# Eight search pieces of the second head group done at the end of the key stage

## The diff under test

The first eight search pieces of group 1 (chunks 0 and 1, four heads each) are taken out of the spread over the first group's tiles. TensorE does them in the key stage, in banks 4 to 7, two behind pair 23, two behind pair 24 and four behind pair 25 of group 0's search; ScalarE copies them to `best` and `seen_words`, four in each of its last two rounds, ahead of `take_row`. The other 44 pieces are spread over the same tiles. The dummy matmuls (`keep_busy`) behind pairs 23 to 25 go, and six are put ahead of `turn_row`. The join of the early pieces runs at tiles 1 and 2.

```diff
+EARLY = 2 * REP
 def ring(u, i):
-    return (i - SEEKS) if u == 0 else (u - 1) * (SEEKS + 1) + i + 1
+    return (i - SEEKS) if u == 0 else (u - 1) * (SEEKS + 1) + i + 1 - EARLY
...
-    for i in range(SEEKS):
-        slots.setdefault(first + i * (last - first + 1) // SEEKS, []).append(i)
+    begun = EARLY if u == 1 else 0
+    for i in range(begun, SEEKS):
+        slots.setdefault(first + (i - begun) * (last - first + 1) // (SEEKS - begun), []).append(i)
...
+    def early_bank(self, i):
+        return self.banks[:, 4 + i % 4, :]
+
+    def seek_early(self, pe, i):
+        c, r = PIECES[1][i]
+        pe.matmul(self.early_bank(i), self.q_seek[:, r // 2, 1, r % 2 * P:(r % 2 + 1) * P],
+                  self.k[1][:, 1, c * CHUNK:(c + 1) * CHUNK], start=True, stop=True).then_inc(self.s_early, 1)
+
+    def copy_early(self, act, i):
+        r, place = PIECES[1][i][1], COPIED_CHUNKS[1].index(PIECES[1][i][0])
+        act.wait_ge(self.s_early, i + 1)
+        act.activation(self.best[:, r, :] if place == 0 else self.seen[:, place - 1, r, :], self.early_bank(i), ACT.Copy
+                       ).then_inc(self.s_copied, 1)
...
+            def seek_early(step):
+                if step == 0:
+                    pe.wait_ge(s_spare_out, 16)
+                    pe.wait_ge(s_terms, ITEMS - 1)
+                if step == 1:
+                    pe.wait_ge(s_terms, ITEMS)
+                for i in ((0, 1), (2, 3), (4, 5, 6, 7))[step]:
+                    if i >= 4:
+                        pe.wait_ge(shared.s_copied, i - 3)
+                    shared.seek_early(pe, i)
...
                     seek_pair(p)
-                    if p >= 23:
-                        pe.wait_ge(s_terms, ITEMS - 1)
-                        keep_busy(pe, shared.banks[:, 4 + 2 * (ITEMS % 2), :], 5 if p < PAIRS - 1 else 8)
+                    if p >= PAIRS - 3:
+                        seek_early(p - PAIRS + 3)
+            pe.wait_ge(shared.s_taken, pair_taken(PAIRS - 2))
+            keep_busy(pe, spare_ps, 6)
             shared.turn_row(pe, 0)
-            keep_busy(pe, shared.banks[:, 4 + 2 * (ITEMS % 2), :], 3)
+            keep_busy(pe, spare_ps, 3)
...
+                if n >= ITEMS - 1:
+                    act.wait_ge(s_lo, ITEMS - 3 if n == ITEMS - 1 else ITEMS - 2)
+                    for i in range(4 * (n - ITEMS + 1), 4 * (n - ITEMS + 2)):
+                        shared.copy_early(act, i)
             shared.take_row(act, 0)
...
             def joins(n):
                 for u in range(1, GROUPS):
                     for half in range(2):
+                        if u == 1 and n == 1 + half:
+                            shared.join(dve, u, EARLY - 1, half)
```

More of the change, by code:

```diff
@@ L155 @@
 COPIED_CHUNKS = [[]] + [[c for c in range(CHUNKS - 1) if not near_chunk(c)]] * (GROUPS - 1)
-FIRST_SEEK = [{min(i for i, (c, _) in enumerate(PIECES[u]) if c * CHUNK // LOAD == l): l for l in range(LOADS)}
-              for u in range(GROUPS)]
+FIRST_SEEK = [None] + [{min(i for i, (c, _) in enumerate(PIECES[u]) if c * CHUNK // LOAD == l): l for l in range(LOADS)}
+              for u in range(1, GROUPS)]
 def joined_heads(u, c):
@@ L266, in __init__ @@
         self.s_seek = sem("s_seek")
+        self.s_early = sem("s_early")
         self.s_out = [sem(f"s_out{i}") for i in range(PARTS)]
@@ L300, in wait_bank @@
         elif before > 0:
-            v, j = divmod(before - 1, SEEKS + 1)
+            v, j = divmod(before - 1 + EARLY, SEEKS + 1)
             self.wait_read(pe, v + 1, j)
```

## What the kernel has to compute

```python
Q = (q @ Wq).reshape(Bq, Mq, H, D).transpose(0, 2, 1, 3)
K = (kv @ Wk).reshape(Bq, Nk, HKV, D).transpose(0, 2, 1, 3)
V = (kv @ Wv).reshape(Bq, Nk, HKV, D).transpose(0, 2, 1, 3)
Q = _apply_rope(Q, cos_q, sin_q)
K = _apply_rope(K, cos_k, sin_k)
scores = jnp.einsum('bhqd,bhkd->bhqk', Q, K) * scale + rel_pos_bias[:, rel][None]
attn = jax.nn.softmax(jnp.where(m, scores, -1000000000.0), axis=-1)
x = x + jnp.einsum('bhqk,bhkd->bhqd', attn, V).transpose(0, 2, 1, 3).reshape(Bq, Mq, H * D) @ Wo
x = x + jnp.tanh(_layernorm(x) @ weight @ aux_weight1 @ aux_weight2 + bias)
```

## The kernel as it stood

| what | value |
| --- | --- |
| busy share of the span: TensorE, VectorE, ScalarE, GpSimd | 90%, 81%, 65%, 64% |
| spans of the 8 cores | 339.5 to 348.4 us |
| key stage ends, first attention matmul | 119.18 us |
| 111 to 119.2 us (8.2): TensorE, VectorE, ScalarE busy | 7.12, 6.43, 1.75 us |
| 119.2 to 130 us (10.8): TensorE, VectorE, ScalarE busy | 10.20, 6.20, 8.81 us |
| 130 to 166 us (36): TensorE, VectorE, ScalarE busy | 35.32, 35.20, 30.90 us |
| 166 to 176 us (10): TensorE, VectorE, ScalarE busy | 6.52, 8.74, 4.67 us |
| granted TensorE clock, 111 to 176 us | 1.00 |

### Profiler output for the unedited kernel

How to read it: one execution, slowest core, us unless ns; L and a number is a source line. 1 busy time by engine, 2 the same in 40 slices (tenths; PEclk the granted TensorE clock), 3 DMA queues, 4 the chain that set the end, 5 groups by cost and what they waited for, 6 DMA issues and landing times. The chain is left out here.

```text
span 348.4 us, 8545 instructions; the slowest of 8 cores (339.5 to 348.4 us)
## 1 busy us (share of the span) xinstructions
PE 311.8 (90%) x3418; PEld 196.4 (56%) x3418; DVE 282.6 (81%) x412; ACT 227.1 (65%) x400; POOL 223.9 (64%) x198
## 2 busy tenths in 40 slices
PE   1958999999999899999699899979988897999994
PEld 0844655655544656556366556646645565677783
DVE  3568688979899659999949989985998998689753
ACT  4455664456442399987489797659968665667754
POOL 2018797988888546776635487754557585679740
PEclk9998988889889999999999999999999999999999
DMA  6865598999966684593210059410006200000000
GB/s 159 256 187 179 119 219 180 210 290 243 222 232 169 166 179 123 99 266 85 64 22 2 3 103 262 109 45 19 3 2 149 98 2 2 2 3 2 2 4 8
DMA packets 22791, 39.06 MB, mean 112 GB/s; under 512 B 3200, under 2 KB 14336, under 8 KB 22688
## 3 DMA queue, kind: packets, MB, share of 16 engines
q1 hardware_dynamic: 22752, 38.52, 43.5%
HBM read 28.13 MB, written 5.15 MB: 96 GB/s over the span
## 5 line engine op out<-in xcount | busy, mean ns | idle before, releaser
L1393 POOL TENSOR_TENSOR prob_lo<-prob 128x512 bf16<-128x512 f32 x121 | 142.1, 1186 | 77.6 <-ACT prob L1247 76.7
L1247 ACT ACTIVATE prob<-banks 128x512 f32<-128x512 f32 x204 | 123.7, 623 | 45.9 <-PE banks L1159 29.2
L1169 PE MATMUL banks<-values,prob 128*128 128x64 f16 x816 | 95.3, 193 | 1.0 <-DVE prob_lo L1304 0.9
L1171 PE MATMUL banks<-values,prob 128*128 128x65 f16 x816 | 95.8, 195 | 0.0
L1173 PE MATMUL banks<-values,prob_lo 128*128 128x65 f16 x816 | 95.1, 192 | 0.0
L1304 DVE TENSOR_TENSOR prob_lo<-prob 128x512 bf16<-128x512 f32 x83 | 74.3, 898 | 21.9 <-ACT prob L1247 21.7
L1169 PEld LDWEIGHTS banks<-values,prob 128*128 128x128 bf16 x816 | 77.2, 97 | 26.3 <-DVE prob_lo L1304 2.4
L1171 PEld LDWEIGHTS banks<-values,prob 128*128 128x128 bf16 x816 | 76.3, 98 | 22.8
L1154 PE MATMUL banks<-q_hihi,k_slot 128*128 128x512 f16 x204 | 77.2, 378 | 0.5 <-PEq L407 0.5
L1159 PE MATMUL banks<-q_low,k_slot 128*128 128x512 f16 x204 | 77.3, 379 | 0.0
L1173 PEld LDWEIGHTS banks<-values,prob_lo 128*128 128x128 bf16 x816 | 76.7, 99 | 0.0
(11 more groups left out here) (135 smaller groups left out, 365.8 us busy)
## 6 DMA issues: line engine op xcount, KB each, us to landing
table_words<-bias_scr SPq DMA_DIRECT2D x16, 512.0 KB, 8.7
tables<-in_cs_k SPq DMA_DIRECT2D x10, 512.0 KB, 7.1
ctxT<-in_ctxT SPq DMA_DIRECT2D x6, 512.0 KB, 9.1
k_scr<-k_slot SPq DMA_DIRECT2D x12, 256.0 KB, 5.0
k_slot<-k_scr SPq DMA_DIRECT2D x24, 128.0 KB, 3.9
k_slot<-k_scr SPq DMA_DIRECT2D x12, 256.0 KB, 5.0
k_slot<-k_slot SPq DMA_DIRECT2D x12, 128.0 KB, 4.2
k_slot<-k_slot SPq DMA_DIRECT2D x24, 64.0 KB, 5.2
```

Source lines behind the costliest of these rows:

```text
L1169: pe.matmul(o_ps[:, r, 0:D], prob_hi[:, n % P_BUFS, rows, 1], values[:, t, u, 0:D], start=(place == 0 and r == 0), stop=False, skip_group_ ...
L1171: pe.matmul(o_ps[:, r, :], prob_hi[:, n % P_BUFS, rows, 1], values[:, t, u, D:VCOLS], start=False, stop=False, skip_group_check=True)
L1247: act.activation(prob[:, n % P_BUFS, :], s_ps[:, n % S_BUFS, :], ACT.Exp, scale=1.0 / SCALE).then_inc(s_exp, 1)
L1393: pool.tensor_tensor(prob_lo[:, n % P_BUFS, :], prob[:, n % P_BUFS, :], prob_hi[:, n % P_BUFS, :, 1], ALU.subtract).then_inc(s_plo, 1)
```

## Forecast, written ahead of the run

A short TensorE, VectorE, ScalarE chain bounds attention's start; TensorE and VectorE are nearly full in the first group's tiles. Late start +5.5, matmuls -1.8, joins -1.0 sum to +2.7 us: 352.8 us, range 348.5 to 357.

## Timing with the edit

Change in run time: +0.81%.

The changed kernel takes 353.82 us (median of 11 runs, 352.8 to 355.31), the kernel before 350.92 us (10 runs beside them): a ratio of 1.0081, 95% interval 1.0058 to 1.0103. That is 2.9 us slower. Some executions run slower, at a lower granted clock; the medians are over all runs and the ratios over the faster ones alone, so the two need not agree exactly.

The account below looks back on a forecast made before the run.

Parts of the forecast that it names:

- TensorE waits for a transfer in front of the last two searched pairs: End of key stage: TensorE waits until about 117.2 between pairs 23 and 24; pair 24 moves from 113.10 to about 117.7.
- the eight copies as what starts attention late: End of key stage: ScalarE's eight copies, 5.3 us, precede the row's copy, moving it from 118.02 to near 123.5.
- TensorE's eight matmuls: First group's tiles: eight search matmuls, spaced 0.22 us, go from TensorE, busy 35.3 of 36 us; gain 1.8 us.
- the hole at the end of the group: Before group 1: one chunk's two VectorE joins, about 2 us, move to attention's start and may shorten it about 1 us.
- The strongest way to the other side: Hole of 166 to 176 us closes wholly (3.5 us), transfer lands two microseconds earlier on the last core: about 348.5 us.

## Looking back

### Why the prediction was right, and which steps of it were not

The time was forecast at 352.8 us, 2.7 above the profiled 350.13, and came to 353.82, 2.9 above the 350.92 beside it. The sum held, but two of its terms did not hold as they were argued. That their errors made up for each other is luck.

**The main cause: TensorE waits for a transfer in front of the last two searched pairs.** The early search matmuls need rows that arrive by one transfer, and they stand ahead of the last two pairs of group 0's search (pairs 24 and 25). It was forecast that the wait, for the transfer issued at 110.9 that takes 6.3 us to land, would hold these pairs until it landed. The profile after shows it: TensorE idle 5.33 us, ended by that transfer, and the first attention matmul 14.0 us behind its issue instead of 8.1 (medians of the cores), 5.9 us late against 5.5 forecast. With the rows that the early pieces need sent ahead by a transfer of their own, everything else of the change kept, attention started 8.5 us behind the issue and the kernel was faster than before the change (ratio 0.9951, 0.991 to 0.9993). With the wait alone put into the kernel before, without early pieces or copies, the time rose by 1.65% (0.98 to 2.32%); ten of its dummy products (matmuls whose results nothing reads) stood behind the wait there, so that figure is not the wait's alone.

**The step that failed: the eight copies as what starts attention late.** Attention waits for a row of group 0's maxima, which TensorE turns and ScalarE copies. It was said that ScalarE could not overlap its eight copies of early pieces, and 5.3 us of them were set in front of the row's copy, ending two microseconds behind the turned row. In the profile after, the last of them ended 0.83 us before the row's copy began, which waited for the turned row (core 7; on two of the eight cores it followed the last copy at once). Without the wait the same eight copies lay in ScalarE's idle time: the row's copy began 0.56 us behind the turned row, against 0.43 before the change. They were also over-priced: two, two and four of them took 1.09, 1.09 and 2.06 us, 4.2 in all. They are not free, though. With the wait kept and filled with dummy products, the row's copy followed the eighth copy at once and began 0.63 us behind the turned row, so that the copies cost 0.2 us there.

**What was missed and filled their place: TensorE's clock.** Behind the 5.33 us of idle the granted clock was 0.50, 1.2 GHz, for the 4.7 us of the two pairs and the early pieces (core 7); the dummy products behind them held the turned row until 122.83, though its operand was ready at 121.60. On two cores the clock was back at 1.00 at 8.9 and 9.2 us behind the issue, and attention started at 12.7 and 12.9; on the other six it was back at 11.4 to 12.0, and attention started at 13.9 to 14.2. With dummy products filling the wait, the clock stayed at 1.00 and attention started 12.1 us behind the issue instead of 14.0. That is 1.9 of the 5.9 us, and the other 4.0 remain at the full clock, where 5.5 had been forecast. The Trainium skill, "TensorE: Matmul & The Clock Gate", section "HAM oscillation — how this bites in real kernels", tells of this: a wait for a transfer between groups of matmuls drops the clock, and the next group starts at the lower rate. The trace agrees, with 1.03 us for two matmuls that take 0.60 when the wait is filled.

**The gain came smaller than forecast, and by another way.** Of 2.8 us, 1.8 were to come from TensorE's eight matmuls, because TensorE was busy 35.3 of 36 us, and 1.0 from VectorE, which was busy 35.2 of the same 36. The first group took 54.4 us instead of 56.7 on the best four cores, 2.3 less, and 1.4 to 1.6 less on the others. But with the same eight matmuls gone, the later pieces back at their old tiles and the rest one to a tile, it took 58.6 us or a little more on every core, so eight matmuls fewer do not shorten it by themselves. By the busy shares, what sets it is VectorE in the part behind the tiles that read the bias table, busy 32.39 of 33.02 us there before and 29.03 of 29.77 after (core 1): its work moved to the start of the group, where it had 5 us to spare. The prediction had VectorE's share as a guess of 1.0 us, for the hole at the end of the group; on core 1 the part behind the bias tiles lost 3.25 us and the part ahead of it took 1.0 more, and that is the 2.3. No run moved VectorE's work alone, so this reading is argued from the traces. The Trainium skill, "Perfetto Trace Analysis", section "Identifying the Most-Contended Engine", says that matmul busy time is not a good measure of how close TensorE is to its limit, because of pipelining, while for VectorE the busy share is a fair one. This case agrees as far as it goes: the part where VectorE was 98% busy shrank with VectorE's work in it, while 35.3 of 36 us on TensorE promised 1.8 us that eight matmuls fewer did not bring by themselves.

**Part of the gain was lost again,** which was not forecast: the even spread brought the first piece that reads the bias table from tile 22 to tile 19, so that on cores whose table landed late VectorE waited for it. In the profile after these are the four cores at 55.1 to 55.3 us. With the early matmuls left out and only the new spread kept, the four cores that waited took 56.1 to 57.3 us in the first group, three of the four others 54.4 and one 55.0. How much of the 2.9 us this is was not isolated: moving the pieces back also undid the gain.

**The strongest way to the other side** (TensorE's idle time at the end of the first group closing wholly, about 348.5 us) did not come: on core 3, TensorE's idle time from the first attention matmul to the turned row was 4.8 us of 55.3 before and 4.9 of 53.0 after.

Still open: 5.9 us of late start less 1.4 to 2.3 makes 3.6 to 4.5 us, and 2.9 were measured. On the cores that ended last in the two profiles the later groups were 0.9 us shorter after the change. The stages of the second and third groups differ by 2.3 and 3.0 us between the cores of the profile before, and no run isolated them.

### What to carry to other kernels

When work is moved ahead into an idle stretch, look at what its inputs arrive with: here 128 KB of a transfer of 816 KB were needed, and two unrelated pairs of matmuls that stood behind the wait in TensorE's program waited for all of it. Sending the needed part early turned 0.8% slower into 0.5% faster. The Trainium skill, "DMA: Bandwidth & Descriptors", section "Rules for kernel authors", has it as issuing early and waiting late. This case agrees: attention started 8.5 us behind the late transfer's issue that way, and 14.0 without it. Before pricing a matmul that goes away, check which engine's busy share is highest in that stretch, and when pieces are spread anew, check each one that waits for a load, since it moves too.

### What the runs showed of the hardware

The granted clock was 0.50 (1.2 GHz) behind 5.33 us in which TensorE did nothing, and 1.00 (2.4 GHz) throughout where 36 dummy passes filled 4.29 us of that wait, with 1.05 us of idle left. Ten dummy products placed behind the wait instead took 2.50 us, against 1.38 at the full clock. ScalarE's copies of 128x512 from PSUM took 2.06 us for four in a row, while the mean of one in the page is 0.64 us. VectorE's low parts took 0.68 us with no GpSimd operation beside them and 0.90 in the mean with one (core 1, first group, after the change). One and the same table load, 512 KB, landed 4.3 us after its issue on one core and 6.1 on another in the same execution; for the wait behind it, the releaser that the trace named was a matmul that had ended 0.6 us before the wait did.
